# Decoder layer on eight cores: queries with the weights moving, all keys first, context squares between the exponentials, context turned by diagonals, residuals and biases added by DVE instead of identity products

## Chip, cores and metric

One Trainium2 chip, 8 cores, one launch. Each core computes the output of 64 tokens and reads all weights itself. The metric is the device time of the slowest core, in microseconds (us).

## What is computed

A post-norm decoder layer on x (2, 256, 512) with a context (2, 512, 512), cut to what matters here:

```
q, k, v = x @ Wq.T + bq, x @ Wk.T + bk, x @ Wv.T + bv          # 32 heads of 16, causal softmax
x = layernorm(x + attention(q, k, v) @ Wo.T + bo)
fn = rmsnorm(ctx) * fn_w                                       # context, 512 rows
Q, K = rmsnorm(x @ xWq.T + bq2) * qn_w, rmsnorm(fn @ xWk.T + bk2) * kn_w
x = layernorm(x + softmax(Q @ K.T / sqrt(512)) @ fn)           # one head
x = layernorm(x + ffn(x))          # gate, up, down with dynamic quantisation to 127 steps
```

## The kernel before

A core holds 64 of the 256 tokens of its batch (32 from each half of 128, so that the causal mask costs the same everywhere); keys, values and the whole context are computed on every core. Features stand on the 128 partitions in four blocks (KC = 4). Everything is f32, which TensorE (PE) works as two instructions for one matmul; only the large cross-key product uses a split in a high and a low part (fp32r, twelve products for each of four blocks, `cross_keys`). Each engine has its own hand-written stream, and the streams meet in semaphores (`done[...]`, `loaded[...]`). All loads but two are issued by SP in the order first, small, rest, wv, context, xwk, rows, wo, xwq, fn_w, gate/up, down.

PE's order is: 17 filler matmuls on zeros (`keep_busy`), then keys and queries of feature block 0 as the four pieces of `first` land, and for blocks 1 to 3 alternately `keys(c)`, `scores(c-1)`, `queries(c)`. The queries are computed with Wq stationary and the core's own 64 tokens moving. `rest` holds Wk and Wq of one block each. DVE spreads the queries over heads (`spread_queries`, L610) and masks the scores (`mask_scores`, L619, two instructions for each of eight groups of heads, n = 0 to 7); ACT copies keys (`keys`, L491) and exponentiates (`exps`, L500). The values (L245) run as two chunks between the last scores and six behind.

After the last exponentials ACT squares the four context row blocks (L545) and takes the root (L487, L488), and DVE multiplies the rows by it (L689). PE turns them by transposes (`turn_context`, L286, four blocks of 128 columns of features each); ACT makes the high part (`context_high`), DVE the low part (`context_low`, L631). POOL makes the low part of xwk (L807), multiplies fn by fn_w (L813) and scales gate/up and down weights (L817, L821). Between them PE turns probabilities (`turn_probs`, L262) and mixes values (`mix`, L275), and DVE picks and sums heads (`select_heads`, L637 to L640).

Then follow the output projection (`project_out`), into a bank that an identity product has filled with x + bo (L385), layernorm 1, cross queries (their bias by an identity product, L390), the key norms (`key_norms`, one product for each of four blocks of squared keys), the softmax, and attended values, to which a product of diag(den) and x2 is added (L439). `x2`, `x3b` and `x3` are normalised out of PSUM banks (`normalise`, L651). `by_half` (L314) does two halves of 256 columns in two column groups of 64. `keep_busy` stands wherever PE waits for a softmax, a norm or a quantisation.

Of the kernel before, what the change touches and what calls it, by code (L numbers as in the profile page):

```python
# [7 lines left out]
ACT = mybir.ActivationFunctionType  # L8
# [5 lines left out]
P = 128  # L14
# [25 lines left out]
START_BUSY, SOFTMAX_BUSY, NORM_BUSY, QUANT_BUSY, INNER_BUSY, LAST_BUSY = 17, 14, 22, 6, 14, 10  # L40
# [9 lines left out]
SMALL = MASK + L  # L50
# [4 lines left out]
def decoder_core(nc, a, out):  # L55
    pe, act, dve, pool = nc.tensor, nc.scalar, nc.vector, nc.gpsimd

    with ExitStack() as ctx:
# [7 lines left out]
        first, rest = sb("first", [KC, L + 2 * P]), sb("rest", [KC - 1, 2, KC, P])  # L66
        small, rows = sb("small", [SMALL]), sb("rows", [ROWS])
        wv, xwk, wo, xwq, gu = (sb(n, [KC, D]) for n in ("wv", "xwk", "wo", "xwq", "gu"))
        down = sb("down", [I // P, D])
        xwk_hl = sb("xwk_hl", [2, KC, D], F32R)  # L70
        fn, fn_hl = sb("fn", [ST, D]), sb("fn_hl", [2, KC, S], F32R)
        fnw_rows, s_gu_rows, s_down_rows = (sb(n, [D]) for n in ("fnw_rows", "s_gu_rows", "s_down_rows"))

        ident, ident_b = sb("ident", [P]), sb("ident_b", [P], BF16)

# [3 lines left out]
        k_t, q_heads, v = sb("k_t", [KC, L]), sb("q_heads", [KC, KT, QH, HALF]), sb("v", [KT, D])  # L79
# [9 lines left out]
        k_sq = rest[:].rearrange("p c w k f -> p (c w k f)")[:, 0:KC * S].rearrange("p (k s) -> p k s", k=KC)  # L89
# [3 lines left out]
        xbo, x2, xq, scn, prob = (sb(n, [F2]) for n in ("xbo", "x2", "xq", "scn", "prob"))  # L93
        x2_t, xq_t, prob_t = (sb(n, [BLOCKS, 2, TQ]) for n in ("x2_t", "xq_t", "prob_t"))
        kappa, own_den, unscale = sb("kappa", [F2]), sb("own_den", [P]), sb("unscale", [P])
# [17 lines left out]
        q_ss, rho_log, rho, top, nm, xden, eps_den = (col() for _ in range(7))  # L113
# [4 lines left out]
        k_bank, q_bank = [bank[0], bank[1]], [bank[7], bank[6]]  # L118
        s_bank, v_bank = bank[2:6], [bank[7], bank[6]]
        t_bank, x_bank, mix_bank, spread_bank = bank[0:2], bank[2:4], [bank[7], bank[6]], bank[4]  # L120
        o_bank, norm_bank, x2t_bank, xq_bank, ks_bank = bank[4], bank[0], [bank[1], bank[7]], bank[5], bank[6]
        xqt_bank, rho_bank, sc_bank, top_bank, den_bank = bank[0:2], bank[7], bank[4], bank[2], bank[3]
        probt_bank, av_bank = [bank[7], bank[6]], bank[5]
        am_bank, qut_bank, gate_bank, up_bank = bank[2], [bank[1], bank[4]], bank[7], bank[6]
        ai_bank, qit_bank, down_bank, norm3_bank = bank[3], bank[1], bank[0], bank[2]

        def sems(names):
# [3 lines left out]
                  [f"first{k}" for k in range(KC)] + [f"rest{c}" for c in range(1, KC)] +  # L131
                  "small rows wv ctx fnw xwk wo xwq gu down s_gu s_down".split()}

        done = sems("zeros eps fold ones qkw k_summed q_summed k q scored masked exp "
                    "v_summed v_dve v_act rden spread own_rden turned even odd mixed attn "
                    "rms fn fn_w fn_turned fn_hi fn_lo xwk_hi xwk_lo xk_summed k_sq kw ks_summed kappa xbo "
                    "o_summed stats stats_both var rstd x2 x2_turned x2_t_act x2_t_dve xq_summed xq xq_turned xq_t_act xq_t_dve "
                    "q_ss rho_summed rho sc_summed top top_both nm prob prob_turned prob_t_act prob_t_dve den_summed own_den "
# [5 lines left out]

        def w_keys(k, c):
            return rest[:, c - 1, 0, k] if c else first[:, k, L:L + P]

        def w_queries(k, c):
            return rest[:, c - 1, 1, k] if c else first[:, k, L + P:L + 2 * P]
# [19 lines left out]
        places = ((0, slice(0, P), slice(L - P, L)), (1, slice(P, 3 * P), slice(0, L)))  # L169
# [3 lines left out]
        def _(sp):  # L173
# [9 lines left out]
            load("ctx", fn[:], a["ctx_rows"])  # L183
# [15 lines left out]
        def _(_pe):  # L199
# [6 lines left out]
            def key_product(c, k):  # L206
                return pe.matmul(k_bank[c % 2][:, 0:L], w_keys(k, c), x_t(k), start=(k == 0), stop=(k == KC - 1))  # L207

            def query_product(c, k):
                own = x_t(k).rearrange("p (b t) -> p b t", b=KT)[:, :, 0:HALF]  # L210
                return pe.matmul(q_bank[c % 2][:, 0:TQ].rearrange("p (b t) -> p b t", b=KT), w_queries(k, c), own,  # L211
                                 start=(k == 0), stop=(k == KC - 1))

            def keys(c):
                pe.wait_ge(loaded[f"rest{c}"], 16)
                if c >= 2:
                    pe.wait_ge(done["k"], c - 1)
# [4 lines left out]
            def queries(c):  # L222
                if c >= 2:
                    pe.wait_ge(done["q"], c - 1)
                for k in range(KC):
                    ins = query_product(c, k)
                ins.then_inc(done["q_summed"], 1)

            def scores(c):

                pe.wait_ge(done["k"], c + 1)
# [3 lines left out]
                for kt, place, keys_of in places:  # L235
# [81 lines left out]
            def project_out(c):  # L317
                pe.wait_ge(done["attn"], c + 1)
                ins = by_half(o_bank, flat(attn[:, c]), wo[:, c], False, c == KC - 1)
                if c == KC - 1:  # L320
                    ins.then_inc(done["o_summed"], 1)

            def key_norms(f):
                pe.wait_ge(done["k_sq"], f + 1)
# [11 lines left out]
            keep_busy(START_BUSY, s_bank[3])  # L336
            for k in range(KC):
                pe.wait_ge(loaded[f"first{k}"], 16)
                ins = key_product(0, k)
                if k == KC - 1:  # L340
                    ins.then_inc(done["k_summed"], 1)
                ins = query_product(0, k)
# [12 lines left out]
            scores(3)  # L355
            values(0, (2, 3)).then_inc(done["v_summed"], 1)
            pe.wait_ge(done["q"], KC)
            values(1, range(KC)).then_inc(done["v_summed"], 1)

            pe.wait_ge(done["fold"], 1)  # L360
# [22 lines left out]
            pe.wait_ge(done["own_rden"], 1)  # L383
            pe.wait_ge(done["xbo"], 1)
            pe.matmul(o_bank[:, 0:F2], ident[:], xbo[:], start=True, stop=False)  # L385
            pe.wait_ge(loaded["wo"], 16)
            project_out(0)
            project_out(1)
            project_out(2)
# [501 lines left out]
```

## Time and profile before

| | us |
|---|---|
| median of 3 runs | 95.22 (94.82 to 95.40) |
| the profiled execution | 95.86 |
| its span on the slowest core (core 5) | 94.1 |
| spans of the eight cores | 90.1 to 94.1 |
| busy on core 5: PE / weight loads / DVE / ACT / POOL | 79.2 / 55.3 / 42.6 / 30.5 / 21.4 |

The span runs from a core's first instruction to its last. PE's busy time holds filler matmuls (11.9 us) and pipelined overlap, so 84% does not mean that PE is at its peak. What counts is the chain of waits that ended last.

### The profile page before, as it was taken

Reading aid. Unit: us, or ns where it says so; the run is one execution under the profiler, and the core shown is the slowest. Engines: PE = TensorE matmul, PEld = TensorE weight load, DVE = VectorE, ACT = ScalarE, POOL = GpSimd, SP = SyncE. Lnnn points to the kernel's source line nnn. Section 1 sums busy time; section 2 is a strip of 40 time slices with the busy share of each in tenths; the row PEclk is TensorE's granted clock in tenths of the full one; section 3 lists DMA queues with packets and bytes.
Section 4 is the critical chain, followed back from the end, with each engine's and each line's share of the span. In section 5 each row is a group of like instructions: output and inputs, shape, how many; then the busy total and the mean of one; then the engine's idle time right before and its main releaser. Section 6 shows DMA issues by size and latency. Waiting matters only on the chain.

```text
span 94.1 us, 1325 instructions; the slowest of 8 cores (90.1 to 94.1 us)
## 1 busy us (share of the span) xinstructions
PE 79.2 (84%) x490; PEld 55.3 (59%) x490; DVE 42.6 (45%) x125; ACT 30.5 (32%) x86; POOL 21.4 (23%) x30
## 2 busy tenths in 40 slices
PE   6939899999999905999997999999969997695740
PEld 4538677787444605597674648667637676383430
DVE  0000204372456199749976832633123038867140
ACT  2200203854749991526040201303453020241020
POOL 6400000000000099708999950000000000000000
PEclk9996558999999995559999999999999999999998
DMA  1999999999999998960000000000000000000001
GB/s 34 196 272 305 303 307 320 348 348 320 342 341 316 143 278 169 260 152 0 0 0 0 7 0 0 0 0 0 7 0 0 0 0 0 0 7 0 0 0 56
DMA packets 3030, 11.36 MB, mean 121 GB/s; under 512 B 336, under 2 KB 848, under 8 KB 2256
## 3 DMA queue, kind: packets, MB, share of 16 engines
q1 hardware_dynamic: 2736, 10.75, 39.0%
q10 hardware_dynamic: 288, 0.52, 2.4%
q8 instruction: 4, 0.07, 0.3%
q14 instruction: 2, 0.02, 0.0%
HBM read 11.15 MB, written 0.13 MB: 120 GB/s over the span
## 4 chain that ended last, share of the span: by engine, by line
PE 60%; DVE 13%; ACT 10%; DMA 9%; issue 4%; SPq 1%; DVEq 0%
PE bank L306 11%; PE bank L314 10%; DMA rest_sb<-rest 9%; PE bank L207 8%; PE bank L203 4%; DVE fn_sb L689 4%; PE bank L238 4%; PE bank L286 3%; PE bank L275 3%; PE bank L211 3%; ACT junk_sb L545 3%; PE bank L262 2%; PE bank L458 2%; ACT probs_sb L500 2%; PE bank L245 2%
## 5 line engine op out<-in xcount | busy, mean ns | idle before, releaser
L306 PE MATMUL bank<-fn_hl_sb,xwk_hl_sb 128*128 128x512 f32 x48 | 12.9, 407 | 0.0
L203 PE MATMUL bank<-zeros_sb 128*128 128x256 bf16 x81 | 11.9, 304 | 0.9 <-DVE zeros_sb L660 0.9
L807 POOL TENSOR_TENSOR xwk_hl_sb<-xwk_sb,xwk_hl_sb 128x512 fp32r<-128x512 f32 x4 | 5.5, 1402 | 29.5 <-ACT xwk_hl_sb L491 29.5
L203 PEld LDWEIGHTS bank<-zeros_sb 128*128 128x128 bf16 x81 | 8.6, 112 | 3.2 <-DVE zeros_sb L660 0.9
L306 PEld LDWEIGHTS bank<-fn_hl_sb,xwk_hl_sb 128*128 128x128 f32 x48 | 8.5, 188 | 2.4 <-issue 0.9
L619 DVE CUSTOM_DVE_ANT_0 probs_sb<-bank,small_sb 128x128 f32<-128x128 f32 (+1 forms) x16 | 4.8, 354 | 10.3 <-PE bank L238 10.3
L500 ACT ACTIVATE probs_sb<-probs_sb,neg_max_sb 128x128 f32<-128x128 f32 (+1 forms) x16 | 7.1, 443 | 5.1 <-DVE neg_max_sb L619 5.1
L207 PE MATMUL bank<-first_sb,rest_sb 128*128 128x256 f32 x24 | 7.7, 475 | 0.4 <-DMA rest_sb<-rest 0.4
L245 PE MATMUL bank<-wv_sb,first_sb 128*128 128x512 f32 x16 | 7.4, 602 | 0.0
L207 PEld LDWEIGHTS bank<-first_sb,rest_sb 128*128 128x128 f32 x24 | 5.4, 238 | 1.4 <-DMA rest_sb<-rest 0.6
L286 PE MATMUL bank<-ident_sb,fn_sb 128*128 128x128 f32 x16 | 3.4, 388 | 3.3 <-DVE fn_sb L689 3.3
L813 POOL TENSOR_TENSOR fn_sb<-fn_sb,fnw_rows_sb 128x512 f32<-128x512 f32 x4 | 5.1, 1304 | 3.4 <-PE bank L286 3.4
L491 ACT ACTIVATE k_t_sb<-bank,small_sb 128x256 f32<-128x256 f32 x4 | 1.9, 474 | 11.7 <-PE bank L207 11.7
L521 ACT ACTIVATE rest_sb<-bank,small_sb 128x512 f32<-128x512 f32 x4 | 2.8, 688 | 8.7 <-PE bank L306 8.2
L817 POOL TENSOR_TENSOR gu_sb<-gu_sb,s_gu_rows_sb 128x512 f32<-128x512 f32 x4 | 5.0, 1291 | 0.0
L286 PEld LDWEIGHTS bank<-ident_sb,fn_sb 128*128 128x128 f32 x16 | 3.0, 213 | 3.4 <-issue 3.4
L275 PE MATMUL bank<-probs_t_sb,v_sb 128*64 128x256 f32 (+1 forms) x32 | 4.2, 387 | 1.0 <-DVE probs_t_sb L627 1.0
L207 PE MATMUL bank<-first_sb 128*128 128x256 f32 x8 | 3.6, 543 | 1.5 <-DMA first_sb<-first 1.5
L487 ACT ACTIVATE st_sb<-st_sb 128x1 f32<-128x1 f32 x3 | 0.9, 294 | 12.3 <-DVE st_sb L656 12.3
L689 DVE TENSOR_SCALAR fn_sb<-fn_sb,ctx_rms_sb 128x512 f32<-128x512 f32 x4 | 3.7, 985 | 2.5 <-ACT ctx_rms_sb L488 2.5
L245 PEld LDWEIGHTS bank<-wv_sb,first_sb 128*128 128x128 f32 x16 | 2.9, 190 | 3.2 <-issue 3.2
L647 DVE TENSOR_SCALAR first_sb<-bank,small_sb,qkw_sb 128x512 f32<-128x512 f32 x4 | 3.2, 811 | 2.4 <-PE bank L306 1.6
(151 smaller groups left out, 125.1 us busy)
## 6 DMA issues: line engine op xcount, KB each, us to landing
rest_sb<-rest SPq DMA_DIRECT2D x3, 512.0 KB, 9.4
wv_sb<-wv SPq DMA_DIRECT2D x1, 1024.0 KB, 13.2
fn_sb<-ctx_rows SPq DMA_DIRECT2D x1, 1024.0 KB, 15.0
xwk_sb<-xwk SPq DMA_DIRECT2D x1, 1024.0 KB, 18.0
wo_sb<-wo SPq DMA_DIRECT2D x1, 1024.0 KB, 21.2
xwq_sb<-xwq SPq DMA_DIRECT2D x1, 1024.0 KB, 24.1
gu_sb<-w_gate_up SPq DMA_DIRECT2D x1, 1024.0 KB, 29.0
rows_sb<-rows SPq DMA_DIRECT2D x1, 704.0 KB, 19.7
```

Of the source, the lines that this page charges most:

```text
L203: pe.matmul(dst[:, 0:2 * P], zeros[:].to_broadcast([P, P]), zeros[:].to_broadcast([P, 2 * P]), start=True, stop=True)
L207: return pe.matmul(k_bank[c % 2][:, 0:L], w_keys(k, c), x_t(k), start=(k == 0), stop=(k == KC - 1))
L245: ins = pe.matmul(v_bank[t][:], x_t(k)[:, t * P:(t + 1) * P], wv[:, k], start=(k == 0), stop=(k == KC - 1))
L275: ins = pe.matmul(sums, v[:, k, n * QROWS:(n + 1) * QROWS], probs_t[:, n % 4, k * 2 * P:(k + 2) * P if k == 0 else 3 * P], start=(k == 0), ...
L286: ins = pe.transpose(x_bank[d % 2][:, block(s)], fn[:, s, block(d)], ident[:])
L306: ins = pe.matmul(x_bank[f % 2][:], xwk_hl[:, s, k, block(f)], fn_hl[:, m, k], start=(i == 0), stop=(i == len(steps) - 1))
L314: ins = pe.matmul(dst[side(g), 0:F2], stationary, moving[:, half(g)], start=first_one, stop=last_one)
L500: ins = act.activation(probs[:, n, place], probs[:, n, place], ACT.Exp, scale=-1.0, bias=neg_max[:, n, kt:kt + 1], accum_out=den[:, n, kt: ...
L689: dve.tensor_scalar(fn[:, s], fn[:, s], ctx_rms[:, s:s + 1], None, ALU.mult).then_inc(done["fn"], 1)
L807: pool.tensor_tensor(xwk_hl[:, 1, k], xwk[:, k], f32(xwk_hl[:, 0, k]), ALU.subtract).then_inc(done["xwk_lo"], 1)
L813: pool.tensor_tensor(fn[:, s], fn[:, s], fnw_rows[:], ALU.mult).then_inc(done["fn_w"], 1)
L817: pool.tensor_tensor(gu[:, k], gu[:, k], s_gu_rows[:], ALU.mult).then_inc(done["gu_scaled"], 1)
```

## The change

Loads: `first` holds Wk of blocks 0 and 1, `rest` Wk of blocks 2 and 3 (512 KB), and a new load `wq` (1 MB) stands between `rest` and `wv`. `small` grows by 64 KB (the mask now has three blocks of 128 columns). The context lands in a buffer of its own.

PE: 32 fillers at the start; keys of all blocks into four banks; then the queries as rows, own tokens stationary and Wq moving in two halves (`by_half`); DVE copies them to SBUF (`q_rows`), PE turns them back (`turn_queries`). Value chunks stand between `turn_queries` and the scores. `turn_context` is now a matmul of the raw context rows with diag(ctx_rms), which POOL makes. The identity products L385, L390 and L439 are gone: DVE adds x + bo to the projection (`x1`), adds the query bias in the copy, and computes z = x2 * den + av, where den comes from a column of ones in `fn` (257 columns moved instead of 256). ACT, not DVE, writes the normalised rows `fn`, in two pairs, only for the attended values. The squared keys of blocks 0 to 2 are summed on DVE (`square_sum`), so two key-norm products are left of four. The squares of the context stand between the exponentials. `qi` is turned ahead of the unscale product. SOFTMAX_BUSY is 10 instead of 14.

```diff
-START_BUSY, SOFTMAX_BUSY, NORM_BUSY, QUANT_BUSY, INNER_BUSY, LAST_BUSY = 17, 14, 22, 6, 14, 10
+START_BUSY, SOFTMAX_BUSY, NORM_BUSY, QUANT_BUSY, INNER_BUSY = 32, 10, 22, 6, 14
...
-            for c in range(1, KC):
-                load(f"rest{c}", rest[:, c - 1].rearrange("p w k f -> p (w k f)"), a["rest"][c - 1])
+            load("rest", rest[:], a["rest"])
+            load("wq", wq[:], a["wq"])
             load("wv", wv[:], a["wv"])
...
+            def turn_queries():
+                for b in range(BLOCKS):
+                    pe.wait_ge(done["q_rows"], BLOCKS if b else 1)
+                    pe.transpose(qt_bank[b][:, 0:P], q_rows[:, block(b)], ident[:]).then_inc(done["q_turned"], 1)
...
             def turn_context(d):
                 if d == 0:
-                    pe.wait_ge(done["masked"], QUADS)
-                    pe.wait_ge(done["fn"], ST)
+                    pe.wait_ge(done["diag"], ST)
+                    pe.wait_ge(done["v_dve"], 1)
+                if d == 1:
+                    pe.wait_ge(done["v_act"], 1)
...
-                    ins = pe.transpose(x_bank[d % 2][:, block(s)], fn[:, s, block(d)], ident[:])
+                    ins = pe.matmul(x_bank[d % 2][:, block(s)], ctx_rows[:, s, block(d)], diag[:, s], start=True, stop=True)
...
+            pe.wait_ge(loaded["rest"], 16)
+            keys(2)
+            keys(3)
+            pe.wait_ge(loaded["wq"], 16)
+            for k in range(KC):
+                ins = by_half(q_bank, x_own(k), wq[:, k], k == 0, k == KC - 1)
             ins.then_inc(done["q_summed"], 1)
-            keys(1)
+            pe.wait_ge(loaded["wv"], 16)
+            values(0, (0,))
+            pe.wait_ge(done["fold"], 1)
+            turn_queries()
+            values(0, (1,))
             scores(0)
-            queries(1)
-            keys(2)
+            values(0, (2, 3)).then_inc(done["v_summed"], 1)
             scores(1)
-            queries(2)
-            keys(3)
+            values(1, (0, 1))
             scores(2)
-            queries(3)
-            pe.wait_ge(loaded["wv"], 16)
-            values(0, (0, 1))
+            values(1, (2, 3)).then_inc(done["v_summed"], 1)
             scores(3)
...
             turn_probs(0)
             turn_probs(1)
-            spread_rden()
             turn_context(0)
             turn_context(1)
-            pe.wait_ge(done["v_dve"], 1)
-            pe.wait_ge(done["v_act"], 1)
+            spread_rden()
             mix(0)
...
-            pe.matmul(o_bank[:, 0:F2], ident[:], xbo[:], start=True, stop=False)
...
-            pe.matmul(xq_bank[:, 0:F2], ident[:], rows[:, ROW_XBQ:ROW_XBQ + F2], start=True, stop=False)
-            project_out(3)
-            cross_keys(2, 0, 4)
+            for c in range(KC):
+                project_out(c)
+            cross_keys(2, 0, 8)
             cross_stats(1, norm_bank)
-            cross_keys(2, 4, 12)
+            cross_keys(2, 8, 12)
+            cross_keys(3, 0, 4)
...
-            pe.matmul(av_bank[:, 0:F2], own_den[:], x2[:], start=False, stop=True).then_inc(done["av_summed"], 1)
```

ACT's stream:

```diff
+            for c in range(KC):
+                keys(c)
             exps(0)
             exps(1)
-            keys(2)
+            act.wait_ge(loaded["ctx"], 16)
+            context_squares(0)
             exps(2)
+            context_squares(1)
             exps(3)
-            keys(3)
-            for n in range(4, QUADS):
-                exps(n)
...
+            context_squares(2)
+            exps(4)
+            context_squares(3)
             rsqrt(ctx_rms[:], ctx_log[:], ctx_ss[:], 1.0 / D, eps_rms).then_inc(done["rms"], 1)
+            exps(5)
             act.wait_ge(loaded["xwk"], 16)
             cross_weights_high(0)
+            exps(6)
             cross_weights_high(1)
+            exps(7)
             act.wait_ge(done["v_summed"], 2)
```

DVE's:

```diff
+            square_sum(1)
+            dve.wait_ge(done["xbo"], 1)
             dve.wait_ge(done["o_summed"], 1)
-            statistics(1, o_bank[:, 0:F2], norm_bank)
+            own(dve.tensor_tensor(x1[:], o_bank[:, 0:F2], xbo[:], ALU.add))
+            statistics(1, x1[:], norm_bank)
...
+            own(dve.scalar_tensor_tensor(z[:], x2[:], av_bank[:, F2:F2 + 1], av_bank[:, 0:F2], ALU.mult, ALU.add))
```

and POOL's:

```diff
+            pool.wait_ge(done["rms"], 1)
+            for s in range(ST):
+                pool.tensor_scalar(diag[:, s], ident[:], ctx_rms[:, s:s + 1], None, ALU.mult).then_inc(done["diag"], 1)
```

## Rows read from the trace of the kernel before

**Rows 1.** Spans of cores: from first to last instruction, mean granted clock.
```profile
core 0: 90.1 us, clock 0.977
core 5: 94.1 us, clock 0.923
```

**Rows 2.** Chain of waits of core 5, front: start us, length us, what.
```profile
23.87 1.77 PE bank L245 x4
...
25.64 0.91 PE bank L238 x8
...
27.21 1.86 ACT probs_sb L500 x8
...
29.71 0.73 ACT junk_sb L545 x2
...
32.54 3.71 DVE fn_sb L689 x4
...
36.39 1.94 PE bank L286 x8
```

**Rows 3.** Chain of waits of core 0, around the turned context.
```profile
33.49 1.06 PE bank L286 x8
...
40.26 2.77 PE bank L306 x12
```

**Rows 4.** Windows of core 5: engines' busy us, PEclk, DMA share, GB/s.
```profile
10.00:15.00 5.00, 4.62 (x17) 3.25 (x17) 0.61 (x2) 0.89 (x2) 0.00 (x0) 0.53 0.95 314
35.00:40.00 5.00, 3.61 (x17) 2.61 (x18) 4.34 (x5) 1.83 (x3) 4.28 (x4) 0.52 0.91 210
```

**Rows 5.** Chain of waits of core 5, middle.
```profile
42.56 0.80 PE bank L275 x8
...
44.17 2.79 PE bank L306 x12
...
53.49 0.43 PE bank L385 x2
...
55.37 0.63 PE bank L390 x2
...
69.54 0.48 DVE scn_sb L727
```

**Rows 6.** Timeline of core 5, issue of wv: start us, length us.
```profile
4.20 0.67 SPq L175 DMA_DIRECT2D wv_sb<-wv  x1
```

**Rows 7.** DMA issues of core 5: KB each, us from issue to landing.
```profile
wv_sb<-wv SPq DMA_DIRECT2D x1, 1024.0 KB, 13.2
```

**Rows 8.** Groups by shape, core 5: count, busy us, mean ns, idle before.
```profile
L491 ACT ACTIVATE xwk_hl_sb<-xwk_sb 128x512 fp32r<-128x512 f32 x4 | 2.3, 620 | 0.0
...
L631 DVE SCALAR_TENSOR_TENSOR fn_hl_sb<-bank,small_sb,fn_hl_sb 128x512 fp32r<-128x512 f32 x4 | 2.9, 748 | 0.5 <-ACT fn_hl_sb L491 0.5
...
L692 DVE TENSOR_TENSOR own_rden_sb<-bank,small_sb 128x1024 f32<-128x1024 f32 x1 | 1.2, 1208 | 0.0
...
L253 PE MATMUL bank<-spread_sb,small_sb 128*64 128x64 f32 x16 | 0.7, 228 | 0.0
```

**Rows 9.** Groups by shape, core 5, the key-norm products.
```profile
L314 PE MATMUL bank<-rest_sb,ones_sb 128*64 128x256 f32 x16 | 2.3, 392 | 0.0
```

**Rows 10.** Source line L640, core 5: duration ns min/median/max, first and last start.
```profile
L640 DVE SCALAR_TENSOR_TENSOR attn_sb<-pair_sums_sb,small_sb x4: 285/1194/1200, 42.6 to 53.0; 128x64 f32<-128x64 f32 x4
```

**Rows 11.** Groups by shape, core 5, normalising from PSUM and like work from SBUF.
```profile
L651 DVE TENSOR_SCALAR x_sb<-bank,st_sb 128x128 f32<-128x128 f32 x2 | 0.7, 408 | 0.7 <-ACT st_sb L488 0.7
...
L777 DVE TENSOR_SCALAR gated_sb<-gated_sb,st_sb 128x128 f32<-128x128 f32 x1 | 0.3, 289 | 0.0
```

**Rows 12.** Chain of waits of core 5, tail.
```profile
70.47 1.59 PE bank L203 x14
...
74.58 0.64 PE bank L439 x2
...
86.98 0.67 PE bank L466 x2
```

More of the change, by code:

```diff
@@ L88, in decoder_core @@
         kw = first
-        k_sq = rest[:].rearrange("p c w k f -> p (c w k f)")[:, 0:KC * S].rearrange("p (k s) -> p k s", k=KC)
+        k_sq = sb("k_sq", [KC, S])
         qkw = sb("qkw", [KC])
-        xbo, x2, xq, scn, prob = (sb(n, [F2]) for n in ("xbo", "x2", "xq", "scn", "prob"))
+        xbo, x1, x2, xq, scn, prob, z = (sb(n, [F2]) for n in ("xbo", "x1", "x2", "xq", "scn", "prob", "z"))
         x2_t, xq_t, prob_t = (sb(n, [BLOCKS, 2, TQ]) for n in ("x2_t", "xq_t", "prob_t"))
-        kappa, own_den, unscale = sb("kappa", [F2]), sb("own_den", [P]), sb("unscale", [P])
+        kappa, unscale = sb("kappa", [F2]), sb("unscale", [P])
         x3b, x3, xs, quant = sb("x3b", [F2], BF16), sb("x3", [F2]), sb("xs", [2, F2]), sb("quant", [2, F2], BF16)
@@ L206, in key_product @@
             def key_product(c, k):
[L207 to L212, printed above, removed]
+                return pe.matmul(k_bank[c][:, 0:L], w_keys(k, c), x_t(k), start=(k == 0), stop=(k == KC - 1))
             def keys(c):
-                pe.wait_ge(loaded[f"rest{c}"], 16)
-                if c >= 2:
-                    pe.wait_ge(done["k"], c - 1)
                 for k in range(KC):
@@ L234, in scores @@
                     pe.wait_ge(done["masked"], 2 * c - 2)
-                for kt, place, keys_of in places:
+                for kt, place in places:
                     for q in range(2):
@@ L431, in _ @@
                 pe.transpose(probt_bank[b][:, 0:P], prob[:, block(b)], ident[:]).then_inc(done["prob_turned"], 1)
-            pe.matmul(den_bank[:, 0:1], both[:], xden, start=True, stop=True).then_inc(done["den_summed"], 1)
             pe.wait_ge(done["fn_w"], ST)
@@ L494, in keys @@
                 act.wait_ge(done["k_summed"], c + 1)
-                copy(k_t[:, c], k_bank[c % 2][:, 0:L], bias=column(BK + c)).then_inc(done["k"], 1)
+                copy(k_t[:, c], k_bank[c][:, 0:L], bias=column(BK + c)).then_inc(done["k"], 1)
             def exps(n):
                 act.wait_ge(done["masked"], n + 1)
-                for kt, place, _ in places:
+                for kt, place in places:
                     ins = act.activation(probs[:, n, place], probs[:, n, place], ACT.Exp, scale=-1.0,
@@ L515, in context_high, with context_squares, normalise_context @@
                 copy(fn_hl[:, 0, d], x_bank[d % 2][:], scale=column(FNW + d)).then_inc(done["fn_hi"], 1)
+            def context_squares(s):
+                own(act.activation(junk[:], ctx_rows[:, s], ACT.Square, accum_out=ctx_ss[:, s:s + 1]))
+            def normalise_context(s):
+                copy(fn[:, s, :, 0:F2], ctx_rows[:, s].rearrange("p (g f) -> p g f", g=2), scale=ctx_rms[:, s:s + 1])\
+                    .then_inc(done["fn"], 1)
             def key_squares(f):
@@ L578, in _ @@
             act.wait_ge(done["nm"], 1)
-            act.activation(prob[:], scn[:], ACT.Exp, bias=nm, accum_out=xden).then_inc(done["prob"], 1)
+            act.activation(prob[:], scn[:], ACT.Exp, bias=nm).then_inc(done["prob"], 1)
             act.wait_ge(done["prob_turned"], 1)
             copy(flat(prob_t[:, 0]), probt_bank[0][:, 0:P]).then_inc(done["prob_t_act"], 1)
+            act.wait_ge(done["eps_den"], 1)
             norm_factor(2, eps_den)
@@ L666, in _ @@
             dve.tensor_tensor(qkw[:], small[:, QNW:QNW + KC], small[:, KNW:KNW + KC], ALU.mult).then_inc(done["qkw"], 1)
+            dve.wait_ge(done["q_summed"], 1)
+            for b in range(BLOCKS):
+                dve.tensor_copy(q_rows[:, block(b)], q_bank[:, block(b)]).then_inc(done["q_rows"], 1)
             spread_queries(0)
@@ L686, in _ @@
                .then_inc(done["rden"], 1)
-            dve.wait_ge(done["rms"], 1)
-            for s in range(ST):
-                dve.tensor_scalar(fn[:, s], fn[:, s], ctx_rms[:, s:s + 1], None, ALU.mult).then_inc(done["fn"], 1)
             turn(1)
@@ L717, in _ @@
             weigh_keys(2)
+            square_sum(2)
             dve.wait_ge(done["xq_summed"], 1)
             for b in range(BLOCKS):
-                dve.tensor_copy(xq[:, block(b)], xq_bank[:, block(b)]).then_inc(done["xq"], 1)
+                dve.tensor_tensor(xq[:, block(b)], xq_bank[:, block(b)], rows[:, ROW_XBQ + b * P:ROW_XBQ + (b + 1) * P], ALU.add)\
+                   .then_inc(done["xq"], 1)
             weigh_keys(3)
@@ L860 @@
                                 L0_xattn_qn_w, L0_xattn_kn_w, L0_xattn_fn_w)], axis=1)
[L861 removed]
+    wk = columns(L0_attn_Wk)
     shared = {
[L863 removed]
+        "rest": wk[:, :, F2:], "wq": columns(L0_attn_Wq),
         "wv": columns(L0_attn_Wv), "wo": columns(L0_attn_Wo), "xwq": columns(L0_xattn_Wq_w), "xwk": columns(L0_xattn_Wk_w),
@@ L868 @@
     }
-    own = [(n // PER_BATCH, key_order(n % PER_BATCH).reshape(KT, PER_BATCH, HALF)[:, 0].ravel()) for n in range(CORES)]
+    own = [(n // PER_BATCH, key_order(n % PER_BATCH)[P - HALF:P + HALF]) for n in range(CORES)]
     in_maps = []
```

179 lines of the change are left out of this document (87 added, 92 removed).

## Prediction

> **What bounds the kernel now.** I read the spans of the cores first [rows 1]: they differ by 4.0 us, and the slowest core sets the time. The chain of waits of the slowest, core 5, shows where it is behind [rows 2]. The scores of the last head group (L238) run at 25.64 us. Then the chain leaves PE: ACT finishes the exponentials, squares the context (L545), DVE scales the context (L689, 3.71 us), and PE, which has nothing to do meanwhile, gets the four context blocks only at 36.39 us. It then turns them at half clock: the eight transposes take 1.94 us there and 1.06 us on core 0 [rows 2, 3]. The granted clock of core 5 was 0.53 at 10 to 15 us and 0.52 at 35 to 40 us [rows 4]; both times PE had been short of work. The first 12 cross-key matmuls end at 44.17 + 2.79 = 46.96 us on core 5 and at 43.03 us on core 0; what follows takes 94.1 - 46.96 = 47.1 us on the one and 90.1 - 43.03 = 47.1 us on the other [rows 1, 3, 5]. So the cores differ only ahead of that point ("the mark"), and I make the sum in two parts: when the slowest core reaches the mark, and what the 47.1 us behind it become.
>
> **Front: a new bound, the value weights.** All keys come first, then the queries, as own tokens stationary against wq (16 matmul instructions), and PE then waits for wv before it even turns the queries (turn_queries stands behind values(0, (0,))). Before, scores waited for no value weights. wv was issued at 4.20 us and landed 13.2 us later, at 17.4 [rows 6, 7]. The bytes ahead of it are the same but for 64 KB more in `small`, so 17.6. keys and queries (under 4 us of PE work) fit between the arrivals of `rest` and wv even if some run at half clock; they cost nothing, and if they were not covered they would cost those 4 us. The longer START_BUSY (32 for 17) ends before the last of `first` matters: at most 15 more instructions, hidden by that same wait for wv.
> From 17.6 at full clock: one value chunk 0.88 (half of L245's 1.77 for two [rows 2]), two transposes 0.3 (0.13 each at full clock [rows 3]), one more chunk 0.88; the copy to SBUF and spread_queries lie beside the chunks. scores(0) start at 19.7, and from the start of scores to the first exponential passes 27.21 - 25.64 = 1.57: 21.3 us.
> From there ACT is the bound. In its order: 8 heads' exponentials at 0.93 (1.86 for two), 4 squares at 0.73 (all [rows 2]), logarithm and exponential of ctx_rms about 0.5, xwk_high twice at 0.57 (2.3 us for four [rows 8]), the copy of v about 0.58 by the same row. Sum 7.44 + 2.92 + 0.5 + 1.14 + 0.58 = 12.6, and 0.2 of waiting for scores(1), which stand behind 1.8 us of value chunks. The copy of v ends at 34.1. Behind it waits turn_context(1), whose bank held v. Ahead of that stand the diagonals, four POOL products of 128 columns after ctx_rms (29.6: five heads, the squares, the root). Their cost is unknown: a quarter of what POOL took for its mostly 512-wide operations (4.28 us for four [rows 4]) is 0.3 each and ends them at 30.8; those operations in full end them at 33.9, and turn_context(0) would push turn_context(1) by 0.9. I take the first, at no cost. ACT's new wait for the context sits behind two exponentials and in front of all others; at 314 GB/s [rows 4] the context lands 3.3 us after wv, 20.9, ahead of 23.2 when it is wanted.
> A context block is now turned by an ordinary f32 matmul, two instructions in place of one. Lower bound: the transpose's 0.13; upper: twice that. I take 0.26 by the doubled count, so 1.05 for four, as the eight transposes of rows 3. Then: turn_context(1) 1.05, spread_rden 0.69, own_rden 1.21 [rows 8] to 37.2; context_low(0) 0.75 to 37.9; turn_context(2) and (3) 1.05 each to 40.0; mix(1) and turning two heads 44.17 - 42.56 = 1.6 [rows 5]; cross keys 2.8. The mark is at **44.5** at full clock, 2.5 us before core 5's 46.96 (but 1.5 us after core 0's 43.03: the new front is tied to the DMA and levels the cores).
> But PE is short of work here also. Its last scores end near 28.8 (paced by DVE, which masks two heads and spreads the next queries between groups), two turned heads take it to 29.7, and it idles there until 30.8 and, after turn_context(0), from about 32 to 34.1. After such spells the clock was 0.52 [rows 4]. At half clock turn_context(1) takes 1.95 as in rows 2, spread_rden 1.3, and turn_context(2) and (3) come after mix(0) and two turned heads that also double: the mark moves to 47.0. Bounds 44.5 and 47.0. With eight cores the slowest will have met most of it: I take **46.5**.
>
> **Behind the mark.** Removed: the identity products of xbo and xbq, 0.43 + 0.63 = 1.06 [rows 5], both on the path; two of the four key-norm products, about half of 2.3 [rows 9], 1.1. In their place DVE adds: square_sum (beside PE's cross keys, free as long as it ends before PE has done eight of them; 0.7 if not), xbo added to the projection (0.4, beside the same), xq's bias in the copy (free: copies become additions). The statistics' round trip is now covered by eight cross-key matmuls where four were.
> POOL scales fn later and in two pairs, since fn is written in two pairs by ACT. attn (L640) took 0.28 us with POOL idle and 1.19 with it busy [rows 10]; select_heads(2) now falls into POOL's gap between the pairs: 0.8 won. Against it: x2 is normalised from SBUF, not PSUM. Its two blocks took 0.41 each (L651); a like operation from SBUF takes 0.29 (L777) [rows 11]. Bounds: 2 x 0.29 (0.24 won), or each stretched by POOL as attn was, 2 x 1.19 (1.6 lost). POOL is scaling gu then; I take 0.85 lost. The Trainium skill ("SBUF — State Buffer", section "SBUF: two separate sides") says that VectorE and GpSimd exclude each other for whole instructions when VectorE works from SBUF in a two-port mode or has two SBUF inputs; by it the normalisation from SBUF becomes liable to the wait and both blocks pay; without it the 0.24 would be won and the sum be 1.1 lower. Rows 10 show the wait for one such operation.
> Sum to scn: -1.06 - 1.1 - 0.8 + 0.85 + 0.2 (the exposed end of the additions) = **-1.9**, from 69.54 - 46.96 = 22.6 to 20.7.
> Tail: after the max PE ran 14 filler matmuls (1.59 us) though prob was done 0.6 before their end; with 10, and no accumulator read on ACT, -0.45. The identity product own_den x2 goes (0.64), a DVE z = x2 * den + av comes (0.4 to 0.5, between half of L631's 0.75 for 512 columns and L651): -0.15. Normalising z from SBUF, POOL idle: -0.2 (rows 11 give 0.12 per 128 columns). qi's transpose no longer stands behind unscale @ x3 (0.67), which now fills the time of the copy: -0.45. Sum **-1.25** [rows 8, 11, 12]. Cross attention now moves 257 columns for 256: nothing.
>
> **Total.** 46.5 + 47.1 - 1.9 - 1.25 = 90.5 us span against 94.1. The profiled execution took 95.86, 1.76 beside its span: 92.3. The median of the runs (95.22) lies 0.64 below the profiled one: **91.6 us**.
>
> **Rivals.**
> B, the clock holds through the gaps on all cores: mark 44.5, time 89.6. For it: the gaps are 1.1 and 2.1 us with a turned context block between, before it was one piece of over 3 us, and the turns are real products now. Against: eight cores must all be lucky. 0.20.
> C, the clock is low on some core already when wv lands (PE is idle at about 9.5 to 10.9, 12.7 to 14.2, 16.2 to 17.6; core 5's clock fell in such a spell [rows 4]): the two chunks and the turns take twice as long, +1.9, all of it passed to ACT's stream: 93.5. 0.20.
> D, gains eaten up: wv lands some 3 us later than 17.6, or POOL makes both blocks of x2 and square_sum wait in full (+1.6) with C: 94.3 to 96. For it: scores hang on the last of 2.7 MB. Against: the same bytes in the same queue. 0.08.
> E, slower: PE stays at half clock over the scores and values stage. That stage holds 7.1 us of values and 3.6 of scores; at half clock the last scores come some 10 us later, ACT's exponentials then follow them, about +8: 99 us. It decides once 3.6 us more of PE's work in this stage is done at half clock, a stretch of over 7 us; the stretches of core 5 before were no longer. 0.07.
> A, the forecast, 0.45, by itself 90.6 to 92.6.
>
> **Numbers.** About 1% can be told from no change. A, B and C (0.85) are faster by more, less a little: 0.84. D is within 1%: 0.09; E and the worst of D slower: 0.07. The range takes in B, A and C and the lower half of D's: 89.3 to 94.4.
>
> **What the profile after would show.** scores(0) start 2 us after wv lands on every core, and spans of cores within 2.5 us of each other; ACT without a gap from the first exponential to v's copy, 12.6 to 12.8 us; granted clock under 1 between 33 and 40 us on the slowest core (A) or 1.00 (B); a turned context block 1.05 us at full clock; 2.1 us less between the mark and scn, with the x2 normalisation above 0.4 each under POOL's gu; no wait of PE between prob and its turning. I am wrong if wv does not gate the scores, if ACT's stream starves, or if the clock in the stage of the scores is low.

## The result, and the profile after

| | before | after |
|---|---|---|
| median of the runs, us | 95.31 (94.82 to 95.76, 4 runs) | 97.37 (96.89 to 97.77, 4 runs) |
| ratio, 95% interval | | 1.022 [1.013, 1.031] |
| profiled execution, us | 95.86 | 97.77 |
| its slowest core, span us | core 5, 94.1 | core 3, 96.0 |
| the mark (end of the first 12 cross-key matmuls) | 46.96 | 47.81 |
| behind the mark | 47.1 | 48.2 |

The forecast was 91.6, and its range ended at 94.4. In this measurement the kernel is slower, by some 2%.

The page of core 3, the slowest: its span, the granted clock in 40 slices, and the engines' shares.
```profile
span 96.0 us, 1342 instructions; the slowest of 8 cores (93.6 to 96.0 us)
...
PE 86.2 (90%) x495; PEld 57.4 (60%) x495; DVE 40.4 (42%) x125; ACT 32.3 (34%) x89; POOL 23.5 (24%) x35
...
PEclk9999988888888885688888888888888888888885
```
From the sixth slice (12 us) on the clock is 0.8, but for two slices at 0.5 and 0.6 (36 to 40.8 us) and the last. In the windows of the profile before it was 1.00 or 0.50, or a mean of the two [rows 4]. Core 1, at a finer grain (columns as in [rows 4]), shows when it falls and what PE did then:
```profile
8.00:10.00 2.00, 2.00 (x11) 1.74 (x11) 0.00 (x0) 0.17 (x1) 0.00 (x0) 1.00 1.09 303
10.00:12.00 2.00, 2.00 (x10) 1.74 (x9) 0.00 (x0) 0.67 (x2) 0.00 (x0) 0.89 0.95 315
12.00:14.00 2.00, 2.00 (x9) 1.45 (x7) 0.00 (x0) 0.47 (x1) 0.00 (x0) 0.81 1.03 324
...
50.00:60.00 10.00, 10.00 (x50) 7.34 (x48) 7.05 (x12) 2.15 (x5) 8.62 (x7) 0.81 0.00 0
```
On core 1 PE was busy throughout, and so it was on cores 2, 4 and 6. The four others lost the clock in the same 2 us with pauses in them, the slowest core most of all:
```profile
10.00:12.00 2.00, 0.90 (x4) 0.66 (x4) 0.00 (x0) 0.69 (x2) 0.00 (x0) 0.92 0.96 311
```
So an idle spell of the core itself, as in [rows 4], is not needed for this fall, nor does one keep it away. At 50 to 60 us PE never pauses: at 0.81 it is the bound there, and in the chain of core 3 PE's work is broken only by one copy of 0.3 us between the mark and 70.9 us. All eight cores have the low clock:
```profile
core 1: 93.8 us, clock 0.834
...
core 3: 96.0 us, clock 0.817
```
The chain of waits of core 3, with the lines that answer to [rows 2, 3, 5]:
```profile
18.01 1.27 PE bank L238 x2
19.28 0.26 PE bank L220 x2
19.54 1.05 PE bank L238 x2
20.60 1.02 PE bank L231 x8
...
29.05 0.99 ACT probs_sb L494 x4
...
34.88 0.49 ACT v_sb L485
35.41 1.77 PE bank L282 x8
...
44.66 3.15 PE bank L302 x12
...
59.02 2.23 PE bank L302 x8
...
71.02 0.48 DVE scn_sb L748
```
The order is the one that was forecast: a value chunk (L238), the turned queries (L220), a chunk, the scores (L231), ACT's stream, and the second turned context block (L282, eight instructions) behind the copy of v. Every PE step takes longer: 3.15 us for the 12 cross-key matmuls, where [rows 3, 5] have 2.77 and 2.79. The half clock of [rows 4] is in it too: from 36 to 38 us core 3 has 0.50, and this block takes 1.77.

Groups by shape, core 3:
```profile
L829 POOL TENSOR_SCALAR diag_sb<-ident_sb,ctx_rms_sb 128x128 f32<-128x128 f32 x4 | 2.4, 604 | 27.6 <-ACT ctx_rms_sb L482 27.6
L703 DVE TENSOR_TENSOR spread_sb<-small_sb,rden_sb 128x512 f32<-128x512 f32 x1 | 1.5, 1471 | 0.0
```
A diagonal takes 0.60 us on POOL, not the 0.3 that I took, and spread_sb 1.47 us (0.69 in the profile before).

In later runs of this same kernel only some executions had the low clock, and then on pairs of cores (0 and 1, 2 and 3, 4 and 5, 6 and 7). I call an execution *low* in which a pair's mean clock is 0.81 to 0.84. Ratios below are to the kernel before, run beside; they leave out the executions more than 1.5% above the fastest of the same kernel or with one half of the chip slower at a lower clock, so all low ones, while medians are over all executions.

### The profile page after: what moved, and what is told of

Its sections match the earlier page's. It is cut to its first block, busy times and chain, and to the rows that moved or that the text cites. A ratio compares the mean times of both kernels' runs of the same rounds, so it can differ in the third digit from the quotient of the medians.

```text
span 96.0 us, 1342 instructions; the slowest of 8 cores (93.6 to 96.0 us)
## 1 busy us (share of the span) xinstructions
PE 86.2 (90%) x495; PEld 57.4 (60%) x495; DVE 40.4 (42%) x125; ACT 32.3 (34%) x89; POOL 23.5 (24%) x35
## 4 chain that ended last, share of the span: by engine, by line
PE 73%; DMA 10%; ACT 8%; DVE 4%; issue 2%; SPq 1%; DVEq 0%; ACTq 0%
PE bank L302 14%; PE bank L310 12%; DMA rest_sb<-rest 10%; PE bank L206 8%; PE bank L238 7%; PE bank L210 5%; PE bank L268 4%; PE bank L282 4%; ACT probs_sb L494 4%; PE bank L231 3%; PE bank L255 3%; PE bank L430 2%; PE bank L451 2%; PE bank L332 2%; SPq L178 1%
## 5 line engine op out<-in xcount | busy, mean ns | idle before, releaser
L206 PE MATMUL bank<-zeros_sb 128*128 128x256 bf16 x100 | 15.9, 324 | 0.9 <-DVE zeros_sb L676 0.9
L206 PEld LDWEIGHTS bank<-zeros_sb 128*128 128x128 bf16 x100 | 11.3, 119 | 4.6 <-issue 1.1
L238 PE MATMUL bank<-wv_sb,first_sb 128*128 128x512 f32 x16 | 9.7, 728 | 0.0
L829 POOL TENSOR_SCALAR diag_sb<-ident_sb,ctx_rms_sb 128x128 f32<-128x128 f32 x4 | 2.4, 604 | 27.6 <-ACT ctx_rms_sb L482 27.6
L282 PE MATMUL bank<-diag_sb,ctx_rows_sb 128*128 128x128 f32 x32 | 5.5, 336 | 1.5 <-POOL diag_sb L829 1.2
L282 PEld LDWEIGHTS bank<-diag_sb,ctx_rows_sb 128*128 128x128 f32 x32 | 4.8, 235 | 2.2 <-POOL diag_sb L829 1.4
L210 PE MATMUL bank<-first_sb,rest_sb 128*128 128x256 f32 x16 | 4.5, 443 | 1.1 <-DMA rest_sb<-rest 1.1
L238 PEld LDWEIGHTS bank<-wv_sb,first_sb 128*128 128x128 f32 x16 | 3.1, 219 | 3.5 <-issue 3.0
L210 PEld LDWEIGHTS bank<-first_sb,rest_sb 128*128 128x128 f32 x16 | 3.5, 222 | 2.1 <-DMA rest_sb<-rest 1.5
L231 PEld LDWEIGHTS bank<-k_t_sb,q_heads_sb 64*128 64x128 f32 x32 | 2.5, 216 | 3.7 <-issue 3.7
L522 ACT ACTIVATE k_sq_sb<-bank,small_sb 128x512 f32<-128x512 f32 x4 | 2.7, 687 | 5.2 <-PE bank L302 5.2
```

The source lines that it names most:

```text
L206: pe.matmul(dst[:, 0:2 * P], zeros[:].to_broadcast([P, P]), zeros[:].to_broadcast([P, 2 * P]), start=True, stop=True)
L210: return pe.matmul(k_bank[c][:, 0:L], w_keys(k, c), x_t(k), start=(k == 0), stop=(k == KC - 1))
L231: ins = pe.matmul(s_bank[(2 * c + q) % 4][:, place], q_heads[r, c, kt].rearrange("p e i -> p (e i)"), k_t[r, c, 0:(P, L)[kt]], start=True, ...
L238: ins = pe.matmul(v_bank[t][:], x_t(k)[:, t * P:(t + 1) * P], wv[:, k], start=(k == 0), stop=(k == KC - 1))
L282: ins = pe.matmul(x_bank[d % 2][:, block(s)], ctx_rows[:, s, block(d)], diag[:, s], start=True, stop=True)
```

## The experiments

Theory 1: the 0.81 clock made the result, and the longer row of filler matmuls at the start (START_BUSY 32 for 17) brings it on. Theory 2: the clock was chance, or belongs to the denser front, and the fillers have no part. Beside them stands the question whether the rest of the sum was right.

### The fillers, down and up

**e1: 17 fillers in the changed kernel.**
```
-START_BUSY, ... = 32, 10, 22, 6, 14
+START_BUSY, ... = 17, 10, 22, 6, 14
```

> The changed kernel with 17 filler matmuls at the start instead of 32. Theory 1 (the longer filler run puts all eight cores at full clock together and the chip answers by granting 0.81 of it for the rest): granted clock back to 0.93 to 0.98, the mark (end of the first 12 cross-key matmuls) at 44.5 to 47 us, the stretch behind it about 44 us instead of 48.2, time 91.5 to 93.5. Theory 2 (the new order of real work, keys of all blocks back to back and then queries and values, draws the 0.81): clock stays at 0.82 and the time at 97 or more.

Measured: 93.37 us (93.25 to 94.39), ratio 0.976 [0.965, 0.988]; no low execution in 4. Against the first measurement one constant made a slower kernel a faster one; e4 shows that it is a matter of chances. The spans of the cores:
```profile
core 3: 90.8 us, clock 0.981
core 4: 88.4 us, clock 1.000
```
The chain of core 4, at full clock throughout:
```profile
16.74 1.13 PE bank L238 x2
...
18.94 0.86 PE bank L231 x8
...
32.78 1.50 DVE spread_sb L703
34.32 0.71 PE bank L246 x16
35.05 1.24 DVE own_rden_sb L708
...
40.78 2.80 PE bank L302 x12
...
54.41 2.02 DVE x_sb L658 x2
...
61.62 0.29 ACT xq_t_sb L485
...
64.98 0.48 DVE scn_sb L748
```
The mark is at 43.58 here. On the slowest core, 3, it is at 43.19 + 2.80 = 45.99:
```profile
18.30 1.12 PE bank L238 x2
...
20.50 0.86 PE bank L231 x8
...
34.55 2.07 PE bank L282 x8
...
43.19 2.80 PE bank L302 x12
```
```profile
34.00:38.00 4.00, 3.75 (x35) 2.91 (x34) 2.72 (x4) 3.17 (x7) 3.79 (x4) 0.63 0.91 183
```
Of the 2.41 us between the two cores 1.56 stand already where the first value chunk starts (18.30 for 16.74), since wv landed later there. The other 0.85 is the clock, which fell to half while PE waited for the context: the turned block takes 2.07 us, at full clock half of it.
Its 96.0 us became 90.8: 1.8 us ahead of the mark and 3.4 behind it (48.2 to 44.8).

**e2: 32 fillers in the kernel before** (START_BUSY 17 to 32 there).

> The kernel before with 32 filler matmuls at the start instead of 17. Theory 1: the granted clock is 0.81 from about 11 us on, all of PE's work behind that is slower, 98 to 100 us. Theory 2: clock as before (0.92 to 0.98) and 94 to 96 us.

Measured: 96.54 us (94.92 to 97.88) against 96.1 of the kernel before there; none low in 4. The fillers alone do not do it in the old front, as far as four executions can say. Nor is the old front free of a low clock: with its 17 fillers the kernel before ran 48 times beside all these runs, and one of these, in this group, took 105.54 us with cores 0 to 3 at 0.79 to 0.85.

**e3: 24 fillers.** One execution.

> The changed kernel with 24 fillers, half of the step. Theory 1: between, clock either 0.82 or 0.95, whichever side of a threshold it falls; time about 97.4 or about 92.5. Theory 2: 0.82 and 97.

Measured: 93.93 us, not low. One execution decides nothing.

**e4: the changed kernel unaltered, on another chip.**

> The changed kernel unaltered, beside the next three on one chip. Theory 1 (32 fillers together with this order of work draw the 0.81 clock): clock 0.82 to 0.84, time 96.9 to 97.8. Rival (the 0.81 belonged to the chip and the hour of the first measurement, not to the kernel): clock 0.95 to 1.0 and time 93 to 94, as with 24 and 17 fillers.

Measured: median 93.69; 2 of 6 low (97.57 on cores 6 and 7, 96.83 on 2 and 3), the other four 93.08 to 93.79, ratio 0.974 [0.968, 0.979]. The kernel before has a median of 96.77 there, so here even the mixture is faster. So the low clock is no property of every execution of this kernel; it comes by pairs of cores, and without it the kernel is as fast as e1.

**e8, e9, e10: 32, 48 and 17 fillers, five rounds, one chip.** If more fillers bring the clock down, 48 must be worst.

> The changed kernel unaltered (32 fillers), in five rounds beside the next two, to count executions. In the second measurement two of six executions held cores at 0.83, in the first all four held all cores there; with 17 or 24 fillers none of fifteen did. Theory 1 (32 fillers make the 0.81 clock likely): at least one execution of five or six at 0.82 to 0.84 on two or more cores, at 96.8 us or above, the others 93.1 to 93.8. Rival (chance of the chip and hour, whatever the fillers): none here, or as many with 17 fillers.

> 48 fillers: the suspected cause enlarged. Theory 1: most executions hold cores at 0.82, median 96.5 or more. Rival: as often as with 32 or 17 fillers; the fillers end near 8.2 us and delay the first keys on the quick cores only, still ahead of the second load, so 93.5 to 94 us.

> 17 fillers. Theory 1: no execution with a core at 0.82 to 0.84, 93.2 to 94.4 us. Rival: as often as with 32 fillers.

Measured: 32: 3 of 6 low, median 95.09, the others 0.969 [0.963, 0.975]. 48: 0 of 6, 92.99, 0.961 [0.957, 0.965]. 17: 0 of 6, 93.42, 0.966 [0.962, 0.970]. The kernel before: 96.86. "The more, the likelier" fell.

**e12, e14, e15: 32, 40 and 28 fillers, another chip.**

> The changed kernel unaltered, the count that the next three are held against. By the twelve executions counted since the first measurement (five of them with pairs of cores at 0.83): two or three of six executions at 0.83 on some cores and 96.4 us or above, the others 92.8 to 93.8.

> 40 fillers, between 32 (five of twelve executions at 0.83) and 48 (none of six). Theory 1: as often as with 32. Rival (a matter of the instant at which fillers give way to the keys, not of their number): none, 92.5 to 94 us.

> 28 fillers, between 24 (one execution, none at 0.83) and 32. Theory 1: some executions at 0.83, fewer than with 32. Rival: none, 93 to 94 us.

Measured: 32: 6 of 8 low, median 96.84 (the two others 93.11 and 93.86), where the kernel before has 96.16. 28: 4 of 6 low, 97.02, the others 0.979 [0.966, 0.992]. 40: 1 of 6, 93.59, 0.976 [0.964, 0.989]. For 32 that is more than the two or three of six expected, and 40 fits neither of its two theories.

**e17: 17 fillers again, a further chip.**

> 17 fillers, to complete the count against 32 on what may be another chip. Theory 1: none of six at 0.83, 93.2 to 94.4 us. Rival (the earlier none of ten was the chip's doing): one to four of six.

Measured: 1 of 6 low (96.92), median 93.63, ratio 0.967 [0.962, 0.973]. So 17 is not proof against it.

Low executions of the changed kernel, all chips, the first measurement included:

| fillers | 17 | 24 | 28 | 32 | 40 | 48 |
|---|---|---|---|---|---|---|
| low, of executions | 1 of 16 | 0 of 1 | 4 of 6 | 15 of 24 | 1 of 6 | 0 of 6 |

The low band was hit by 28 and 32, and missed by 17 and by 48. Within one chip, 32 against 48 and 17 gave 3 against 0 and 0 of 6, and 32 and 28 against 40 gave 6 of 8 and 4 of 6 against 1 of 6. 32 and 17 met on one chip only, in the six executions each of e8 and e10; the rest of their difference is across chips.

### The dense front

**e5 and e16: 32 fillers, but only the first block of keys on the pieces of `first` as they land, the second after `rest`.**
```
-                for c in range(2):
-                    ins = key_product(c, k)
-                    ...
+                ins = key_product(0, k)
+            ins.then_inc(done["k_summed"], 1)
             pe.wait_ge(loaded["rest"], 16)
+            keys(1)
             keys(2)
```

> The changed kernel with its 32 fillers, but only the keys of block 0 on the arrival of the first pieces; block 1 follows when the second load has landed. Theory 1a (the clock is drawn by PE being dense from the fillers through the two key blocks): clock back to 0.95 to 1.0 and 93 to 94.5 us, the extra 0.9 us of keys hidden ahead of wv. Theory 1b (the dense stretch of keys 2 and 3 and the queries draws it): still 0.82 and 97 us.

> 32 fillers, but only the keys of block 0 on the arrival of the first pieces (block 1 after the second load). Theory 1a (32 fillers running straight into two blocks of keys draw the 0.81): no execution of six with cores at 0.83 and 94.5 to 95.5 us. Theory 1c (the fillers alone draw it): three or four of six, as for the unaltered kernel (15 of 24).

Measured: e5 0 of 2 low, 95.0, ratio 0.989 [0.984, 0.993]; e16 4 of 7 low, median 98.38. Two executions had looked like a cure; seven more took it back. Two key blocks among the arrivals are not needed for the low clock.

**e13: 32 fillers on the version of e11 below,** whose front from 16 us on is another.

> Scores ahead of wv, POOL waiting for x2, and 32 fillers. Up to the queries, 16 us, this is the changed kernel. Theory 1b (the 0.81 is drawn by what runs before 11.6 us, where the clock fell in the first measurement): two or three of six executions at 0.83 as in the unaltered kernel, 92 us or above; the others 88.9 to 90.5. Rival (what comes later draws it): none.

Measured: 2 of 6 low, both on cores 0, 1, 4 and 5; median 90.18, the others 0.942 [0.932, 0.952]. The profiled execution was a low one, with both kinds of pairs side by side:
```profile
core 0: 93.7 us, clock 0.835
core 1: 93.1 us, clock 0.835
core 2: 85.8 us, clock 1.000
core 3: 88.2 us, clock 0.981
core 4: 94.1 us, clock 0.834
core 5: 94.7 us, clock 0.823
core 6: 86.0 us, clock 0.995
core 7: 86.6 us, clock 0.995
```
Windows of core 4, then of core 2, over the same 2 us:
```profile
10.00:12.00 2.00, 1.55 (x7) 1.02 (x6) 0.00 (x0) 0.84 (x2) 0.00 (x0) 0.90 0.92 315
...
10.00:12.00 2.00, 1.75 (x8) 1.57 (x9) 0.00 (x0) 0.49 (x2) 0.00 (x0) 1.00 1.03 315
```
The clock fell at 10 to 12 us, so nothing that the program does after 16 us is needed for it. The price stands in one execution: 93.9 us for the four low cores on average, 86.7 for the four others.

### The rest of the sum

**e6: 17 fillers, and queries turned and scores(0) ahead of the wait for wv.** It asks whether the wait for wv costs anything.
```
-            pe.wait_ge(loaded["wv"], 16)
-            values(0, (0,))
             pe.wait_ge(done["fold"], 1)
             turn_queries()
-            values(0, (1,))
             scores(0)
-            values(0, (2, 3)).then_inc(done["v_summed"], 1)
+            pe.wait_ge(loaded["wv"], 16)
+            values(0, (0, 1))
             scores(1)
```
and so on, each later pair of chunks one score group later.

> The changed kernel with 17 fillers, queries turned and scores(0) ahead of the wait for wv; each pair of value chunks behind a scores stage. My step 'wv gates the scores': the first exponential comes 1.5 us earlier (19.3 for 20.9 us), all of it passed on through ACT to the mark; 93.4 - 1.5 = 91.9 us. Rival (the gate is harmless, ACT's stream starves behind value chunks or the context instead): 93.0 to 93.8 us.

Measured: 91.59 us (91.47 to 91.84), ratio 0.953 [0.950, 0.957]. Scores start at 17.1 to 18.3 on the eight cores, where e1 has 18.9 to 20.5. The slowest core, 7: chain, then its clock where e1's core 3 had 0.63.
```profile
18.23 0.93 PE bank L231 x8
...
40.12 2.81 PE bank L302 x12
...
76.00 3.57 PE bank L450 x32
```
```profile
34.00:38.00 4.00, 3.44 (x39) 2.94 (x36) 3.61 (x7) 1.71 (x4) 2.66 (x3) 1.00 1.00 243
```
So the order that waits for wv first cost 1.8 us (93.37 to 91.59; on e6's own chip e10 has 93.42). The scores start earlier, and the clock holds: with the value chunks one group later PE has work for 4.73 of the 6 us from 28 to 34 (core 7), where the cores of e1 had 3.1 to 3.7, and the clock at 34 to 38 us is 1.00 on all eight cores, where e1 has 0.59 to 0.85 on seven.

What makes core 7 the slowest now comes later: its gate and up products (L450, 76.00) take 3.57 us at a clock of 0.54, and 1.97 on the seven other cores. The same stage takes 3.3 to 3.6 us on the slowest core of the profiles of e7, e11 and e18 too, and 1.97 on every core of e1. I had not looked for the clock there, and no run here mends it.

**e7: 17 fillers at the start, and fillers in the gap around the first turned context block.**
```
             turn_probs(1)
+            pe.wait_ge(done["masked"], 6)
+            keep_busy(22, s_bank[0])
             turn_context(0)
+            keep_busy(6, s_bank[0])
             turn_context(1)
```

> The changed kernel with 17 fillers and 22 and 6 fillers on zeros in the two gaps around turn_context(0). My step 'PE is short of work there and the clock drops to half on the slowest core': granted clock 1.00 through 30 to 40 us on all cores, span of the slowest core 88.5 to 89.2 for 90.8, time 91.5 to 92.2. Rival (fillers draw the 0.81 clock here too): clock 0.81 from there on, 95 us or more.

Measured: 92.81 us (92.02 to 93.29), ratio 0.962 [0.943, 0.982]. The clock at 34 to 38 us is 1.00 on all eight cores of the profiled execution, as in e6, while the scores still wait for wv. That is worth 0.6 us against e1 (93.37 to 92.81), which the two intervals don't tell apart; by it some 1.2 of e6's 1.8 us would be the earlier scores, an estimate. The clock came out as expected. The span of the slowest core did not, 91.0 for 88.5 to 89.2, and the time lies above its 91.5 to 92.2. Cores 1, 2, 3, 5 and 7 have 88.4 to 89.1, but on cores 0, 4 and 6 the gate and up products take 3.3 to 3.6 us for 1.97: the clock won at 34 us was lost again at 77.

**e11 and e18: e6, and POOL waits for x2 before it scales gu.**
```
+            pool.wait_ge(done["x2"], BLOCKS)
             pool.wait_ge(loaded["gu"], 16)
```

> Scores ahead of wv (17 fillers), and POOL starts scaling gate/up only when both blocks of x2 are written. My step 'POOL makes the normalisation of x2 out of SBUF wait': the two blocks took 2.0 us together in the run with scores first; without POOL beside them 0.6, and everything behind 1.4 us earlier: 90.1 to 90.5 us for 91.6. Rival (the 2.0 us is the cost of the source or of the two instructions themselves, or the cross-key matmuls hide the gain): x2 stays at 2.0, or the time within 0.3 of 91.6.

> 17 fillers, scores ahead of wv, POOL waiting for x2, in five rounds for an interval. 88.9 to 90.5 us, 6 to 7% under the kernel before, no execution at 0.83.

Measured: e11 89.82 us (88.87 to 90.51) on the chip on which e6 had 91.59; e18, on another chip, 90.69 (89.07 to 91.75), 0.2 above its expectation. The ratio of e18, 0.925 [0.916, 0.933], stands on two of its six executions; its median is 0.936 of the 96.93 of the kernel before. None low in 4 and 6. Groups by shape, core 3 of e6:
```profile
L657 DVE TENSOR_SCALAR x_sb<-x_sb,st_sb 128x128 f32<-128x128 f32 x2 | 2.0, 1034 | 0.7 <-ACT st_sb L481 0.7
```
and of e11:
```profile
L843 POOL TENSOR_TENSOR gu_sb<-gu_sb,s_gu_rows_sb 128x512 f32<-128x512 f32 x4 | 5.4, 1390 | 6.7 <-DVE x_sb L657 6.7
...
L657 DVE TENSOR_SCALAR x_sb<-x_sb,st_sb 128x128 f32<-128x128 f32 x2 | 0.6, 346 | 0.7 <-ACT st_sb L481 0.7
```
1034 ns each with POOL at work, 346 ns with POOL held back: the two instructions were waiting for POOL, not computing. POOL's 6.7 us of new idle time did not show in the time. This version beats both kernels.

## Why the prediction was wrong

**The failed step** is the cost of the longer START_BUSY: "at most 15 more instructions, hidden by that same wait for wv". Their time is hidden indeed: without the low clock 32 fillers have 93.08 to 93.79 (e4) and 17 have 93.25 to 94.39 (e1). What they changed is how often the clock of everything behind them is low. With 32 all eight cores had a mean clock of 0.81 to 0.84 in each of the four executions of the first measurement (the profiled one shows 0.81 from 10 to 12 us on), and some pair had it in 15 of 24 in all; with 17, otherwise the same kernel, in 1 of 16. That the fillers brought it in the first measurement is inferred from these counts: all eight cores at once never came again, and 17 fillers did not run there. I had costed the clock at two levels only, full and half, and looked for it in PE's idle spells alone [rows 4]; this level came on cores with and without a pause. Rival E had the clock low over the scores and values, by idling and at half, and my sentence on what would prove me wrong ends with that clock; its chance of 0.07 was for another cause. Rival C had a low clock when wv lands, as a passing delay of 1.9 us; this one stayed.

**What it cost.** Forecast span 90.5, measured 96.0. In e1 the slowest core has 90.8. Of the 5.2 us between, 1.8 lie ahead of the mark and 3.4 behind. Behind it the chain of e1 leaves PE for ACT and DVE at many places; at 0.81 PE is busy 10.00 of the 10 us from 50 on and is the bound there.

**The other steps**, read from e1, where the failed one is taken out:
- wv gates the scores: forecast at 19.7, measured 18.9 to 20.5. Right. By e6 another order saves 1.8 us, part of it by the clock.
- The mark: forecast 44.5 at full clock and at most 47.0 with the clock lost, 46.5 taken; measured 43.58 (core 4, full clock) and 45.99 (core 3). The mechanism of rival A, the forecast, is right: seven cores lost clock at 34 to 38 us (0.59 to 0.85). Its price was taken too large, 2.0 us for the 0.85 measured on core 3, and the scores of core 3 start 0.8 later than forecast. So 45.99 lies near 46.5 in part by luck. e7 has rival B's clock in the forecast's order: it gave 92.81, not 89.6. e6's 91.59 is another order's.
- A turned context block: forecast 1.05 at full clock, measured 2.05 for two (L282 x16). Right.
- Levelled cores: e1's spans lie in 88.4 to 90.8, within the 2.5 us. Right.
- ACT's stream: forecast 12.6 to 12.8 us from the first exponential to the end of v's copy; on core 4 of e1 it goes from 20.51 to 32.95, 12.4 us, with one wait of 0.38 for DVE in it. Right. wv landed at 16.7, 0.9 ahead of the 17.6 forecast, and the mark at full clock came 0.9 ahead of the 44.5.
- Diagonals: 0.60 each, not 0.3. At next to no cost: on core 6, whose chain runs through them, turn_context(1) started at 34.45 and the copy of v had ended at 34.40.
- spread_sb, DVE's product ahead of spread_rden, I had not costed, since it lay beside other work. It took 1.50 us in e1 where the profile before has 0.69, and PE waited 0.2 for it on core 4. Small.
- From the mark to scn: forecast -1.9 (20.7), measured 64.98 - 43.58 = 21.4, so -1.2. The 0.7 missed lie mainly in the key norms, forecast at -1.1. From the turning of x2 to the end of the scores the chain before has 36 such instructions (L314) in 4.19 us, e1's core 4 has 28 (L310) in 3.54; and PE now waits 0.35 (61.60 to 61.95) for ACT's copy of xq_t, which a key-norm product covered before. That leaves 0.3 of the 1.1. x2 took 2.02 where I had 1.67, but PE's wait for it was 0.9, near the 0.85 of the sum. The 0.8 won for select_heads(2) came true: that attn took 0.28 us in POOL's gap. e11 shows the cause of x2's cost, as [rows 10] had suggested. The rule that I cited from the Trainium skill ("SBUF — State Buffer", "SBUF: two separate sides") is borne out by e11: 1034 ns against 346.
- Tail: forecast -1.25, measured 88.4 - 64.98 = 23.4 against 94.1 - 69.54 = 24.6, so -1.15. Right.
- Total without the low clock: 92.3 for a profiled execution forecast, 93.29 measured; 91.6 for the median, 93.37 measured, in the range. The sum was 0.3 short in the span and 0.7 in what lies around it (2.5 us for 1.76), and the median did not lie below the profiled execution, as it had by 0.64 before.

**What stays open.** Why 28 and 32 fillers bring the low clock often and 40 and 48 seldom. The fillers move when PE's first products on real data run in step on the cores, but no run here separates that from the fillers themselves. Whether 32 fillers bring it in the old front (e2) rests on four executions. Also open is why the first measurement had it on all eight cores and later ones on one to three pairs.

## What to carry to other kernels

A constant that only fills idle time is a change like any other: put it in a run of its own. Here the change with 17 fillers made the kernel 2.4 to 3.4% faster in all three measurements; with 32 the median lay above that of the kernel before in two of four (97.37 to 95.31, 96.84 to 96.16) and below it in two. Read the granted clock of all cores over several executions before any line of the chain; a median over a mixture of two levels (93.1 to 98.4 us here) is not a time of the kernel. And where POOL works on SBUF beside short DVE steps of the path, hold POOL back by one wait if it has time to spare: here it took 2.0 us to 0.6.

## What the runs showed of the hardware

- TensorE's clock has a third granted value, 0.81 of full. It came at 10 to 12 us, in pairs of cores, with PE busy for all of these 2 us on some (core 1) and for 0.90 of them on another (core 3). Behind it the clock was 0.81 or, in short stretches, 0.50.
- One and the same DVE product, spread_sb, 512 columns wide, has two prices. Groups by shape of core 5 before, then of core 4 of e1:
```profile
L684 DVE TENSOR_TENSOR spread_sb<-small_sb,rden_sb 128x512 f32<-128x512 f32 x1 | 0.7, 691 | 0.0
```
```profile
L703 DVE TENSOR_TENSOR spread_sb<-small_sb,rden_sb 128x512 f32<-128x512 f32 x1 | 1.5, 1485 | 0.0
```
In e1 POOL works on xwk beside it (31.21 to 33.71); that this is the cause, as it is for x2, was not tried.
